# A graph transformer layer with routed experts: closing, experts and combination as one stage over two parts of the tokens, and half of the edge loop's one-hots on GpSimd and ScalarE

### Which function is being tuned?

```python
xn = layernorm(x)
# two layers of graph attention, 4 heads of 64, with 194 attributes of each edge
def tconv(x):
    q, k, v = x @ Wq + bq, x @ Wk + bk, x @ Wv + bv
    e = edge_attr @ We
    logits = einsum("ehc,ehc->eh", q[dst], k[src] + e) / sqrt(64)
    ex = exp(logits - segment_max(logits, dst)[dst])
    a = ex / (segment_sum(ex, dst)[dst] + 1e-16)
    return segment_sum((v[src] + e) * a, dst) + x @ Ws + bs
x = x + tconv2(relu(tconv1(xn))) + linear_attention(xn)
# experts: 8 of them, each token goes to its best 2
xn = layernorm(layernorm(x)) * gamma + beta
top, idx = top_k(xn @ Wr + br, 2);  w = softmax(top)
for e in range(8):
    h = gelu(xn @ W1[e] + b1[e])                # 256 -> 512
    y = y + (h @ W2[e] + b2[e]) * w_full[:, e]  # 512 -> 256
return x + y
```

### What does the change do?

`front`, `experts` and `combine` become one stage, `feed`, over two parts of the tokens: turns 0 to 3 (28 blocks) and turns 4 to 6 (21 blocks). Each part has its own rows, its own tables and its own expert tiles, 63 and 49, thus 112. The first part is closed and routed ahead of the expert tiles. The closing and routing of the second part is spread over the steps of the expert loop, as is the gathering and combination of the first part's results; the gathers of the second part come behind the last tile. `x1` stays on the chip, in the room that `acc` frees. In the edge loop the one-hots of every second half chunk are made by a subtraction on GpSimd and two passes (Abs, Relu) on ScalarE, where VectorE compared before. The diff, cut:

```diff
--- before.py
+++ after.py
@@ -65,9 +65,12 @@
     z.NSP = -(-z.NS // P) * P
     z.U = z.NSP // P
     z.G = z.NSP // 32
-    z.NE = 2 * z.NB + EX - 1
-    z.CAPT = z.NB + 1
     z.UB = max(d for d in range(1, 8) if z.NB % d == 0)
+    turns_in_all = z.NB // z.UB
+    z.first = -(-4 * turns_in_all // 7)
+    z.parts = [(0, z.first), (z.first, turns_in_all)]
+    z.NE = [2 * z.UB * (b - a) + EX - 1 for a, b in z.parts]
+    z.CAPT = [z.UB * (b - a) + 1 for a, b in z.parts]
     return z
@@ -775,7 +778,7 @@
         s_we, s_np, s_far, s_oht, s_ix, s_step, s_spare, s_zero, s_none, s_pe, s_kj, s_vj, s_prod, s_red = (
             st.sem(n) for n in ("s_we", "s_np", "s_far", "s_oht", "s_ix", "s_step", "s_spare", "s_zero", "s_none", "s_pe", "s_kj", "s_vj", "s_prod", "s_red"))
         s_oh, s_w, s_ape, s_acc, s_init = (st.sem(n) for n in ("s_oh", "s_w", "s_ape", "s_acc", "s_init"))
-        s_resc, s_vinit, s_off, s_abs = (st.sem(n) for n in ("s_resc", "s_vinit", "s_off", "s_abs"))
+        s_resc, s_vinit, s_off, s_abs, s_ohs = (st.sem(n) for n in ("s_resc", "s_vinit", "s_off", "s_abs", "s_ohs"))
         s_mt, s_m, s_D, s_et, s_ex, s_Y = (st.sem(n) for n in ("s_mt", "s_m", "s_D", "s_et", "s_ex", "s_Y"))
         NM = 12
         block = st.block()
@@ -838,10 +841,17 @@
             pool.wait_ge(s_none, 1)
             pool.sem_inc(s_step, 1)
+            def offsets(m, par):
+                need(pool, s_ape, HT * m - HT)
+                nc.gpsimd.tensor_tensor(oh[:, par, :, :], g.free[:, :].unsqueeze(1).to_broadcast([P, HT, P]),
+                                        g.relS[:, bass.ds(m * HT, HT)].unsqueeze(2).to_broadcast([P, HT, P]), ALU.subtract).then_inc(s_off, 1)
             def chunk(c, k0, u, kept, more):
                 p = k0 % 2
                 for j in range(T):
                     h = j // HT
+                    if j == 14 and lagged(c, 16):
+                        offsets(2 * c - 2, 0)
                     if j % 4 == 2 and (not isinstance(c, int) or 0 <= c * T + j - 14 < NS):
                         if not main(c):
                             pool.wait_ge(s_vj, NS // 2)
@@ -876,9 +886,17 @@
                 nc.scalar.activation(oht[:, h, :], oht[:, h, :], ACT.Relu, bias=g.ones[:, 0:1], scale=-1.0).then_inc(s_oht, 1)
             keyed(0, 0, 0)
+            def onehot(done, par):
+                act.wait_ge(s_off, done)
+                nc.scalar.activation(oh[:, par, :, :], oh[:, par, :, :], ACT.Abs).then_inc(s_abs, 1)
+                act.wait_ge(s_abs, done)
+                nc.scalar.activation(oh[:, par, :, :], oh[:, par, :, :], ACT.Relu, bias=g.ones[:, 0:1], scale=-1.0).then_inc(s_ohs, 1)
             def chunk(c, k0, u, kept, more):
                 p = k0 % 2
                 for j in range(T):
+                    if j == 16 and lagged(c, 16):
+                        onehot(c, 0)
                     if j == 4 and main(c):
                         keyed(2 * c + 1, c, 1)
                     if j == 14 and (not isinstance(c, int) or c + 1 < NCH):
@@ -934,7 +952,7 @@
                     if lagged(c, j):
                         n = c * T + j - LAG
                         if j % HT == 6:
-                            pe.wait_ge(s_oh, 2 * c - (2 if j < HT else 1))
+                            pe.wait_ge(*((s_oh, c - 1) if j < HT else (s_ohs, c)))
                         pe.wait_ge(s_w, n + 1)
                         need(pe, s_acc, n - 1)
                         par = 1 if 6 <= j < 16 else 0
@@ -1061,8 +1079,8 @@
                             reduce(c - 1, o, HT - 1)
                     elif main(c):
                         reduce(c, p, q - 1)
-                    if j % HT == 0 and lagged(c, j + 6):
-                        onehot(2 * c - (3 if j < HT else 2), 1 if j < HT else 0)
+                    if j == 0 and lagged(c, 6):
+                        onehot(2 * c - 3, 1)
                     if q == 4 and closed(c):
                         step(10)
                         nc.vector.tensor_tensor_scan(B2[:, rev], pen[:, o, 1, rev], F2[:, rev], GY[:, 16:17], ALU.add, ALU.max).then_inc(s_m, 1)
@@ -1079,29 +1097,38 @@
             dve.sem_inc(s_step, 1)
-def front(nc, z, g, a):
-    UB, NB, NE, CAPT, NI = z.UB, z.NB, z.NE, z.CAPT, z.NB // z.UB
-    with Stage(nc, "fin") as st:
+def feed(nc, z, g, a, out):
+    UB, NB, NI, KH = z.UB, z.NB, z.NB // z.UB, HID // P
+    RS, RX, RY, RG = 3, 6, 4, 10
+    NA, NC = z.NE[0], sum(z.NE)
+    most = max(z.NE)
+    wide = max(b - a_ for a_, b in z.parts) * UB
+    START = {i: 11 * (i - z.first) for i in range(z.first, NI)}
+    BEST = {z.first: 21, z.first + 1: 32, z.first + 2: 42}
+    WHOSE = {z.first: 26, z.first + 1: 34, z.first + 2: 43}
+    COUNT = {z.first: 30, z.first + 1: 36, z.first + 2: 44}
+    SEND = {z.first: 33, z.first + 1: 40, z.first + 2: 47}
+    PLACE = {i: COUNT[i] + 2 for i in COUNT}
+    LAST = COUNT[NI - 1]
+    with Stage(nc, "ffn") as st:
...
-        sk = st.sb("sk", [P, 2, UB, D])
+        sk = st.sb("sk", [P, RS * UB, D])
...
+        def ring(i, j):
+            return (i % RS) * UB + j
+        def kept(b):
+            return g.acc[:, (b - AHEAD) % (NB + AHEAD), 0:D]
+        def part(i):
+            return 0 if i < z.first else 1
+        def tile(t):
+            return (0, t) if t < NA else (1, t - NA)
+        def later(t, i, k):
+            return t == START[i] + k
+        def pair_end(i, j):
+            return i * UB + min(j | 1, UB - 1) + 1
+        def turned_into(i, j):
+            return pX[:, j % 2, 0:D] if part(i) == 0 else pT[:, j % 2, :]
+        def logits_in(i):
+            return pY[:, 0, 0:EX * UB] if part(i) == 0 else pq[:, 0, 0:EX * UB]
+        def places_in(i):
+            return pY[:, 1, 0:EX * UB] if part(i) == 0 else pq[:, 1, 0:EX * UB]
+        def total_in(k):
+            return pH[:, 0, 0:EX] if k == 0 else pq[:, 2, 0:EX]
+        def before(plan_of, t):
+            return z.first + sum(plan_of[i] < t for i in plan_of)
+        def routed(t):
+            return z.first * UB + sum(later(u, i, 13 + j // 2 * 2) for i in START for j in range(UB) for u in range(t + 1))
+        def fetched(q):
+            return NA + 6 + q * 3 // 4
+        inside = sum(fetched(2 * b + 1) <= NC - 2 for b in range(UB * z.first))
+        def first_gathers(t):
+            return [q for q in range(2 * inside) if fetched(q) == t]
+        def last_gathers():
+            return range(2 * inside, 2 * NB)
...
+            def ready(k):
+                sp.wait_ge(s_tab, k + 1)
+                sp.wait_ge(s_zs, 16 * EX * (k + 1))
+                sp.wait_ge(s_zp, 32 * EX)
+                for i in range(*z.parts[k]):
+                    for j in range(UB):
+                        sp.wait_ge(s_sc[i % RS][j], 32 * (i // RS) + 32)
+            def load(t):
+                k, n = tile(t)
+                if n == 0:
+                    ready(k)
+                if t >= RX:
+                    sp.wait_ge(s_tx, t - RX + 1)
+                row = table(nc, sp, trow[0:1, t:t + 1], (EX * z.CAPT[k] + EX - 1) * P)[0]
+                sp.dma_start(xr[:, t % RX, :], g.xsD[k][bass.ds(row, P), :]).then_inc(s_x[t % RX], 16)
+            def store(t):
+                k, n = tile(t)
+                sp.wait_ge(s_yo, t + 1)
+                sp.dma_start(g.ysD[k][n * P:(n + 1) * P, :], yo[:, t % RY, :]).then_inc(s_st[t % RY], 16)
+            def result(b):
+                sp.wait_ge(s_o, b + 1)
+                sp.dma_start(out[b * P:(b + 1) * P, :], kept(b)).then_inc(s_out, 16)
+            for i in range(min(RS, NI)):
+                skips(i)
+            for e in range(EX):
+                sp.dma_start(g.W1[:, e, :, :], a["W1"][e].rearrange("(c p) n -> p c n", p=P)).then_inc(s_big, 16)
+            sp.dma_start(g.b1[:, :, :], a["b1_T"]).then_inc(s_big, 16)
+            sp.dma_start(g.b2[:, :, :].rearrange("p e n -> p (e n)"), a["b2"].rearrange("e n -> (e n)").partition_broadcast(P)).then_inc(s_big, 16)
+            skips(3)
             sp.wait_ge(s_zr, 1)
-            rows = g.xsD.rearrange("(t p) d -> p t d", p=P)
-            for k in range(EX):
-                sp.dma_start(rows[:, EX * CAPT + k, :], zr[:, :]).then_inc(s_zs, 16)
-            sp.wait_ge(s_pad, 1)
-            first = table(nc, sp, zrow[0:1, :], (EX * CAPT - 1) * P)
+            pads(0)
+            pads(1)
             for e in range(EX):
-                sp.dma_start(g.xsD[bass.ds(first[e], P), :], zr[:, :]).then_inc(s_zs, 16)
-            sp.wait_ge(s_zs, 32 * EX)
+                sp.dma_start(g.W2[:, e, :, :], a["W2"][e].rearrange("(c p) n -> p c n", p=P)).then_inc(s_big, 16)
+            skips(4)
+            skips(5)
+            ends(0)
+            for t in range(RX):
+                load(t)
+            for t in range(NC + 4):
+                if t + RX < NC:
+                    load(t + RX)
+                if t == 8:
+                    skips(6)
+                if t == 49:
+                    ends(1)
+                if 0 <= t - 3 < NC:
```

(293 more changed lines are left out.)

491 lines of the change are left out of this document (166 added, 325 removed).

### What did one profiled run look like?

How to read it: one execution, slowest core, us unless ns; L and a number is a source line. 1 busy time by engine, 2 the same in 40 slices (tenths; PEclk the granted TensorE clock), 3 DMA queues, 4 the chain that set the end, 5 groups by cost and what they waited for, 6 DMA issues and landing times. The chain is left out here.

```text
span 4926.3 us, 106809 instructions
## 1 busy us (share of the span) xinstructions
PE 4220.0 (86%) x19226; PEld 3392.6 (69%) x19227; DVE 3859.0 (78%) x8597; ACT 2758.4 (56%) x10270; POOL 2653.2 (54%) x2716
## 2 busy tenths in 40 slices
PE   2986999999999999978899999999999995369960
PEld 1554788878877778843477878877877883359960
DVE  3443999999999999975599999999999997622222
ACT  0120577777777777761167777776777775323310
POOL 1000777767767767620276766776776771432235
PEclk9998999999999999989999999999999997579985
DMA  4435877777777777734587777777777774422235
GB/s 79 141 113 171 234 213 217 220 212 217 210 207 215 212 209 219 217 104 145 174 229 215 215 211 213 216 210 200 216 217 208 217 218 140 146 82 70 70 98 151
DMA packets 600986, 895.45 MB, mean 182 GB/s; under 512 B 113302, under 2 KB 465878, under 8 KB 600247
## 3 DMA queue, kind: packets, MB, share of 16 engines
q0 software_dynamic: 150656, 488.11, 34.6%
q1 hardware_dynamic: 385206, 329.29, 24.0%
q10 hardware_dynamic: 64512, 71.59, 4.1%
HBM read 794.21 MB, written 94.44 MB: 180 GB/s over the span
## 5 line engine op out<-in xcount | busy, mean ns | idle before, releaser
L861 POOL DMA_INDIRECT edge_kv<-kvD,edge_ix x1760 | 1829.3, 1039 | 970.9 <-issue 552.4
L900 ACT ACTIVATE edge_w<-edge_vj,edge_ex 128x64 f32<-128x64 f32 x7040 | 1863.6, 337 | 661.5 <-PE edge_pa L941 419.9
L918 PE MATMUL edge_ps<-edge_We,edge_ea 112*128 112x256 f32 x7040 | 1847.6, 384 | 51.5 <-DVE edge_prod L1053 27.5
L918 PEld LDWEIGHTS edge_ps<-edge_We,edge_ea 112*128 112x128 f32 x7040 | 1330.3, 191 | 294.3 <-issue 57.8
L941 PE MATMUL edge_pa<-edge_w,edge_oh 128*128 128x260 f32 x3520 | 1100.6, 395 | 124.3 <-DVE acc L975 88.1
L922 PE MATMUL edge_ps<-acc,edge_oht 128*128 x3520 | 1059.4, 382 | 0.6 <-issue 0.6
L941 PEld LDWEIGHTS edge_pa<-edge_w,edge_oh 128*128 128x128 f32 x3520 | 621.4, 190 | 329.5 <-ACT edge_w L902 159.4
L975 DVE TENSOR_TENSOR acc<-acc,edge_pa 128x260 f32 x1760 | 728.6, 414 | 100.0 <-PE edge_pa L941 48.1
L922 PEld LDWEIGHTS edge_ps<-acc,edge_oht 128*128 128x128 f32 x3520 | 676.4, 192 | 97.4 <-issue 2.0
L1021 DVE TENSOR_TENSOR edge_kj<-edge_kv,edge_ps 128x512 f32<-128x512 f32 x880 | 597.1, 678 | 68.4 <-PE edge_ps L922 30.5
L1053 DVE TENSOR_TENSOR edge_prod<-edge_kj,edge_ps 128x512 f32<-128x512 f32 x880 | 596.4, 678 | 0.0
(11 more groups left out here) (239 smaller groups left out, 3172.8 us busy)
## 6 DMA issues: line engine op xcount, KB each, us to landing
edge_ea<-ea_t_dram SPq DMA_DIRECT2D x1760, 112.0 KB
edge_kb<-relD SPq DMA_DIRECT2D x178, 160.0 KB
edge_kv<-kvD,edge_ix POOLq DMA_INDIRECT x1760
kvD<-nodes_kvs ACTq DMA_DIRECT2D x98, 256.0 KB
exp_xr<-xsD SPq DMA_DIRECT2D x105, 128.0 KB
ysD<-exp_yo ACTq DMA_DIRECT2D x105, 128.0 KB
edge_pen<-penD SPq DMA_DIRECT2D x352, 32.0 KB
W<-W_dram SPq DMA_DIRECT2D x16, 512.0 KB
```

The source lines that it names most:

```text
L861: nc.gpsimd.indirect_dma_start(out=kv[:, j % HT, :], out_offset=None, in_=g.kvD, in_offset=bass.IndirectOffsetOnAxis(ap=ix[:, h, j % HT:j ...
L900: nc.scalar.activation(w[:, j % 4, h * CA:h * CA + C], vj[:, slot, h * C:(h + 1) * C], ACT.Copy, scale=ex[:, x, h, k:k + 1])
L918: nc.tensor.matmul(ps[:, j % 4, 0:D], ea[:, j % HT, k, :], We[:, k, :], start=(k == 0), stop=(k == 1))
```

### How long did it take before?

| | |
|---|---|
| time, median of 3 runs | 4930.37 us (4925.77 to 4937.72) |
| the profiled execution | 4928.2 us, span 4926.3 us |
| PE busy | 4220.0 us (86%) |
| DVE busy | 3859.0 us (78%) |
| ACT busy | 2758.4 us (56%) |
| POOL busy | 2653.2 us (54%) |
| last one-hot of the edge loop starts at | 4112.9 us |
| expert tiles | 4364.1 to about 4755 us |
| gathers of the combination | 4764.8 to 4916.4 us |

### What was predicted before the run?

It took VectorE to bound the edge loop, TensorE the expert tiles and gather issue the combination. Gains of 135 us behind the edges and 60 us in them, 195 us, gave 4,740 us, range 4,670 to 4,815.

### Faster or slower?

The kernel needs nearly the same time, 0.43% less.

The kernel after takes 4902.96 us (median of 16 runs, 4892.57 to 4922.93), the kernel before 4927.54 us (17 runs): a ratio of 0.9957, 95% interval 0.9945 to 0.997.

A forecast was written before the change was run, and what follows sets the result against it.

The forecast's parts named there:

- Behind the edges: After the edge loop: 90 us saved ahead of the expert tiles, 51 us added, 96 us saved in the combination, 135 us gained.
- The 10 us ahead of the first tile: Between last slot and first expert tile: 10 us more saved, off a stretch of 33 us.
- the 25 us for routing between tiles: Expert loop: routing 21 blocks, with ScalarE and VectorE work between tiles, adds some 25 us.
- the 10 us of drain: After the last expert tile: 10 us added to 65 us for the 42 gathers that stay.
- the combination's term: After the last expert tile: 56 of 98 gathers move into the expert loop, saving 96 us.
- VectorE sets the pace of a chunk: Edge loop: VectorE never idles within a chunk; one one-hot fewer brings 37.2 to about 35.8 us, at most 123 us.
- ScalarE's two passes take half of the gain: Edge loop, slot 16: TensorE's weighted sum waits for two passes of 1.36 us; half the gain lost, 60 us counted.
- GpSimd's subtraction fits in its idle time: Edge loop: the subtraction should fit in GpSimd's idle time; no cost was counted.
- The rival that was named: Edge loop: ScalarE's bursts and GpSimd's operation delay TensorE 2 to 3 us per chunk, 200 us; about 4,990 us; slower: 0.04.

### Why was the prediction wrong?

The forecast was 4,740 us: 135 us gained behind the edges and 60 us in the edge loop. Measured were 4902.96 us against 4927.54 us (ratio 0.9957, 0.9945 to 0.997). The main cause of this small gain is the operation that the change puts on GpSimd in the edge loop: it costs 187 us. With the new stage behind the edges alone the kernel took 4789.6 us, and the edge part raised this by 113 us instead of lowering it. Those 113 us were taken apart with kernels in which TensorE uses a fixed one-hot for every second half chunk, so that the new work can be left out: with neither GpSimd's subtraction nor ScalarE's two passes the kernel took 4700.4 us, with the passes alone 4716.5 us, with the subtraction alone 4887.3 us. So VectorE's relief gives 89 us, the passes cost 16 us and the subtraction 187 us, which makes 114 us.

- **Behind the edges: right, in its sum and in its terms.** The forecast took 90 us off the time to the first expert tile (measured 91: from 238 to 148 us), added 51 us to the expert tiles (measured 52: 439 us for 112 tiles, 387 for 105), and took 96 us off the combination (measured 98: from the last tile to the end 77 instead of 175 us). The larger part came from the pace of rows of the kernel before: 26.8 us per turn, 3.72 us per tile, 1.56 us per gather. The 10 us ahead of the first tile, the 25 us for routing between tiles and the 10 us of drain had no row. The last gathers ran faster than counted, 1.25 us each and not 1.56, so the combination's term was right in its sum and in part by luck.
- **VectorE sets the pace of a chunk: right, and its relief is real.** The forecast said that without one one-hot a chunk falls from 37.2 to about 35.8 us, at most 123 us in all. Where nobody paid for the one-hot, the commonest chunk took 35.8 us, and the kernel gained 89 us. It is less than 123 because not every chunk fell by 1.4 us: the mean over all of them went from 37.7 to 36.7 us.
- **ScalarE's two passes take half of the gain: wrong size.** Counted were some 60 us; they cost 16 us (4700.4 to 4716.5 us).
- **GpSimd's subtraction fits in its idle time: this is the step that failed.** It was put at nothing and costs 187 us (4700.4 to 4887.3 us), 2.1 us in each of 88 chunks. No row stood behind it. GpSimd was busy for 54% of the span, but for 346 of 500 us (69%) within the edge loop; there it waited 61 us for VectorE, in 38 waits of up to 5.8 us, each ahead of a gather that needs a free buffer. With the subtraction alone it still waited 67 us for VectorE, so that idle time did not take the new work up.
- **The rival that was named** held that ScalarE's bursts and GpSimd's operation hold up TensorE by 2 to 3 us per chunk, 200 us in all, and end at about 4,990 us. The sum was right, as the two cost 203 us (16 and 187), but not its division: nearly all of it is GpSimd's. 4,990 us is the kernel before with 135 us gained behind the edges and 200 us lost; what it left out is VectorE's relief of 89 us, with which it comes to about 4,900 us.

What goes with the loss is seen in the traces. VectorE takes the 20 tiles of a chunk in ten pairs, and GpSimd issues one gather per slot, one slot per tile. With neither operation the gather of slot 14 is issued 2.2 us behind that of slot 13, and that of slot 16 waits until 2.6 us behind that of slot 15; with the subtraction, which stands ahead of slot 14, these medians are 4.5 and 1.3 us. Some 10 us behind the start of the subtraction VectorE falls idle before its sixth pair, for a median of 2.1 us, 72 times of 88; with neither it does so once. TensorE's transpose at slot 13, which needs VectorE's result behind that pair, is late by the same. It isn't the gathered data that VectorE waits for: in one chunk of the kernel after, the last recorded landing of the two gathers of its tiles is at 3142.9 us, and VectorE was past its own wait for them at 3151.1, but the sum starts at 3153.8. It is TensorE's signal. SyncE waits for the same signals, and it got past its waits for those of tiles 10 to 13 at a median of 2.1, 3.5, 2.4 and 1.1 us behind the end that the trace gives to the matmul, where it is 0.03 us for each of the four with neither operation. In the chunk named, three of them came within 0.25 us, from 3153.8 us on, though the recorded matmuls end at 3150.2, 3152.0 and 3153.7.

That the profiler estimates the ends of matmuls is what the Trainium skill says ("Perfetto Trace Analysis", section "Per-engine timelines"), with the signal pushed only once PSUM has acknowledged the writes. By that rule a late signal needs no late record, and the trace agrees: 14 ns in most tiles, a median of 3.5 us for tile 11 here.

Two readings are ruled out. One is a lock between GpSimd and VectorE: the additions of 512 elements took 678 ns on average before and 680 ns after, and the longest 689 and 690 ns. The Trainium skill ("SBUF — State Buffer", section "SBUF: two separate sides") says that the port which the two share is held by one of them for a whole instruction, and lets an instruction of VectorE with two operands in SBUF contend only with a GpSimd operation that reads SBUF; these additions have one in SBUF and one in PSUM, and the unchanged duration agrees. The other is TensorE's clock. Its lower level, 1.2 GHz of 2.4, was granted in the edge loops for 131 us after the change and for 70 us before, but in the trace of the kernel after none of that time lies in the 13 us ahead of any of the 68 late pairs, and 24 of its 32 stretches begin 1.9 to 4.0 us behind one, after TensorE had stood idle.

What stays open is the last link, why an operation on GpSimd ahead of slot 14 goes with late signals of TensorE some microseconds later. That it goes by way of the gathers, which are issued late and close together, is argued from their times and not shown: no run moved the gathers without the operation. Open too is how the loss grows. In place of the subtraction of 2.33 us (ratio 0.9927, against 0.9554 with nothing), half a subtraction of 1.27 us gave 0.9621 and copies of 2.27 us 0.9656, while copies of 2.68 us gave 0.9894. By these ratios the loss is 33, 50 and 167 us, against 184 us for the whole subtraction. The loss is not in proportion to the length; a threshold near 2.3 us would fit, and so would a share of the kind of instruction on top. Moved three slots later, the subtraction cost a little less (0.9909 against 0.9957 for the whole change), and the idle time moved with it, from the sixth pair to the ninth.

### What carries over to other kernels?

An engine that issues the gathers of a loop has no free time just because it waits: ask ahead of which slot its waiting lies, and do not put work ahead of a gather at nothing until a run with that work on a spare tile shows it. Here 1.3 us per chunk cost 33 us in all and 2.3 us between 50 and 187 us, so the length alone does not tell the price. A change of two parts is to be forecast and measured part by part: here one part gained 134 us, the other could have gained 89 us, and taking 1.48 us of work per chunk from VectorE put 2.3 us on GpSimd, which cost 187 us. Where stages run one behind the other and each has one limiting engine, the pace from start to start in the rows gave the larger part of what cutting and overlapping them brought; here the sum came out within 3 us, with estimates in it that no row bore out.

### What was not expected of the hardware?

TensorE's signals can reach the engines that wait for them in a burst, 3.5 us (median, for tile 11 of the chunk) behind the matmul's end in the trace, while the records of TensorE keep a pace of 1.7 to 2.0 us per tile (medians) up to the transpose at slot 13. GpSimd's subtraction of 1280 elements with two broadcast operands took 2.33 us and its copy 1.26 us, VectorE's comparison of the same shape 1.48 us. Nearly the same length of work on GpSimd at the same place, 2.27 and 2.33 us, cost 50 and 187 us.
